# Orders of the side steps given by tables for the first and the last image

### Which function is being tuned?

```python
x = x + conv3x3(gn(x))                        # layer 0
h1 = relu(bn(nin_w @ gn(x)))                  # layer 1
for direction in 4:                           # as read, channels flipped, pixels flipped, both
    dt = softplus(...); B, C = ...; u = silu(causal_conv(in_proj @ h1))
    h[d, n, t] = exp(dt[d, t] * A[d, n]) * h[d, n, t-1] + dt[d, t] * u[d, t] * B[n, t]
    y[d, t] = sum_n h[d, n, t] * C[n, t] + D[d] * u[d, t]
    y *= silu(z)
x = x + relu(bn(nin2_w @ (mean of the four out_proj(y) + h1)))
x = x + x * gate(x)                           # layer 2: means of rows and columns, two short scans
x = x + post_w @ circuit(pre_w @ gn(x))       # layer 3: a 4-qubit circuit on each pixel
```

### Which lines change?

`best_plan` lays the programs "first" and "last". Before, it tried 36 paces (`PACES`, 3.2 to 4.95 us for a unit) without shifts, and took the plan with the shortest modelled length. Now, for these two kinds, it lays one plan at the pace of the middle images (`PACE` 4.74, `WITHIN` 0.3) with a table of shifts for each kind, one number (in half microseconds) for each side step. The tables have five streams for "first" and six for "last". The steps, their engines, the waits that their data need and the programs of the middle images, the set-up and the finish stay; the kinds "begin" and "finish" are laid as before.

```diff
+OTHER_SHIFTS = {
+    "first": [
+        (1977, 2380, 2281, 1996, 2477, 623, -401, -406, -255, -197, 619, 494, 257, 406, 70, -72, -6521, -6502,
...
+    ],
+    "last": [
+        (1, 54, 294, 593, 395, 2084, -4780, -4878, -4552, -4570, -291, -462, -624, -883, 905, 997, 597, 227, 207,
...
+    ],
+}
...
 def best_plan(streams, kind, paces):
+    if kind in OTHER_SHIFTS:
+        return lay(streams, kind, PACE, WITHIN, OTHER_SHIFTS[kind])[0]
     plan, length = min((lay(streams, kind, pace) for pace in paces), key=lambda x: x[1])
```

### What did one profiled run look like?

How to read it: one execution, slowest core, us unless ns; L and a number is a source line. 1 busy time by engine, 2 the same in 40 slices (tenths; PEclk the granted TensorE clock), 3 DMA queues, 4 the chain that set the end, 5 groups by cost and what they waited for, 6 DMA issues and landing times.

```text
span 13693.8 us, 182039 instructions
## 1 busy us (share of the span) xinstructions
PE 11889.6 (87%) x67228; PEld 8271.3 (60%) x67228; DVE 12477.9 (91%) x8406; ACT 11898.3 (87%) x18047; POOL 13045.4 (95%) x3978
## 2 busy tenths in 40 slices
PE   7888888888888888888888888888888888888886
PEld 4566666666666666566666566665666666666654
DVE  7899999999999999999999999999999999999985
ACT  6888888888888888888888888888888888888884
POOL 7999999999999999999999999999999999999995
PEclk8999999999999999999999999999999999999997
DMA  5566566656566666566665665655666656666552
GB/s 191 224 226 228 228 224 230 235 224 229 221 235 232 228 228 226 226 230 233 226 230 221 233 231 226 230 226 226 234 230 225 230 223 230 233 227 228 226 213 115
DMA packets 544698, 3067.83 MB, mean 224 GB/s; under 512 B 60378, under 2 KB 60474, under 8 KB 281538
## 3 DMA queue, kind: packets, MB, share of 16 engines
q1 hardware_dynamic: 543810, 3056.18, 59.1%
HBM read 2990.40 MB, written 48.76 MB: 222 GB/s over the span
## 4 chain that ended last, share of the span: by engine, by line
POOL 33%; PE 22%; issue 16%; ACT 13%; DVE 9%; DMA 4%; POOLq 0%; DVEq 0%; SPq 0%; ACTq 0%
POOL ring L983 24%; PE work L1481 10%; POOL ring L966 8%; PE y_acc L1496 7%; DVE ring L1469 6%; ACT ring L1160 3%; ACT L1000 3%; DMA cb_rows_scratch<-stack 2%; PE y_acc L1481 2%; DVE slot L1455 2%; PE slot L1496 1%; DMA b_rows<-cb_rows_scratch 1%; PE slot L1481 1%; ACT slot L1160 1%; ACT z_t L1069 1%
## 5 line engine op out<-in xcount | busy, mean ns | idle before, releaser
L983 POOL TENSOR_TENSOR ring<-ring,c_rows 128x2048 f32<-128x2048 f32 x2048 | 9297.0, 4548 | 392.6 <-DVE ring L1469 375.4
L1469 DVE TENSOR_TENSOR_SCAN ring<-ring,slot 128x1024 f32<-128x1024 f32 x2560 | 5817.8, 2280 | 218.7 <-PE slot L1496 82.3
L1496 PE MATMUL y_acc<-wk,ring 128*128 128x128 f32 x32768 | 4513.7, 284 | 671.7 <-POOL ring L983 656.5
L1496 PEld LDWEIGHTS y_acc<-wk,ring 128*128 128x128 f32 x32768 | 3984.0, 147 | 1506.1 <-POOL ring L983 850.8
L1469 DVE TENSOR_TENSOR_SCAN ring<-slot,ring 128x1024 f32<-128x1024 f32 x1536 | 3495.0, 2276 | 370.4 <-POOL ring L966 266.4
L966 POOL TENSOR_TENSOR ring<-du,b_rows 128x1024 f32<-128x1024 f32 x1536 | 3634.2, 2369 | 64.7 <-DMA b_rows<-cb_rows_scratch 53.3
L1160 ACT ACTIVATE ring<-dt,a_neg 128x1024 f32<-128x1024 f32 x2560 | 2846.2, 1139 | 19.6 <-PE y_acc L1496 9.8
L1000 ACT ACT_TABLE_LOAD x1883 | 2415.9, 1283 | 33.7
L1455 DVE TENSOR_TENSOR slot<-du,slot 128x1024 f32<-128x1024 f32 x1856 | 2246.1, 1210 | 73.5 <-PE slot L1481 71.4
L1481 PE MATMUL work<-h_new,fused 128*128 128x512 f32 x4096 | 1936.5, 603 | 8.6 <-DVE padded L1334 3.1
L1160 ACT ACTIVATE slot<-dt,a_neg 128x1024 f32<-128x1024 f32 x1536 | 1707.1, 1113 | 240.6 <-DVE ring L1469 230.6
(11 more groups left out here) (178 smaller groups left out, 9934.9 us busy)
## 6 DMA issues: line engine op xcount, KB each, us to landing
c_rows<-cb_rows_scratch SPq DMA_DIRECT2D x2048, 1024.0 KB, 4.7
b_rows<-cb_rows_scratch SPq DMA_DIRECT2D x1536, 512.0 KB, 5.6
x_next<-in_x SPq DMA_DIRECT2D x32, 512.0 KB, 5.6
x_new_scratch<-x_next SPq DMA_DIRECT2D x32, 512.0 KB, 7.8
h_old<-h_new SPq DMA_DIRECT2D x32, 512.0 KB, 7.9
x_old<-x_new_scratch SPq DMA_DIRECT2D x32, 512.0 KB, 10.1
out<-x_old SPq DMA_DIRECT2D x32, 512.0 KB, 7.9
cb_rows_scratch<-stack SPq DMA_DIRECT2D x128, 116.0 KB
```

What stands on the lines that cost most here:

```text
L983: pool.tensor_tensor(pair, pair, c_rows[:, k % CB_BUFS, :, :], ALU.mult).then_inc(prod_ready, 1)
L1469: dve.tensor_tensor_scan(slot, a, b, 0.0, MUL, ADD).then_inc(scan_done, 1)
L1496: ins = pe.matmul(chunk(out_t, j), chunk(x, j), kc("ident"), is_transpose=True, start=start and j % (BANK // P) == 0, stop=stop, skip_grou ...
```

### How long did it take before?

| what | value |
|---|---|
| time, median of 3 runs | 13694.34 us (13693.98 to 13705.42) |
| the profiled execution's own time | 13695.55 us |
| its span in the trace | 13693.8 us |
| GpSimd (POOL) busy | 13045.4 us (95%) |
| VectorE (DVE) busy | 12477.9 us (91%) |
| ScalarE (ACT) busy | 11898.3 us (87%) |
| TensorE (PE) busy | 11889.6 us (87%) |
| first image, by GpSimd's units | about 100 to 520 us |
| middle images | about 520 to 13102 us |
| last image | about 13102 to 13557 us |
| finish | 13557 to 13694 us |

### What was expected?

The prediction took GpSimd to bound the kernel, with only its idle time in the first and last image to win: 13694 - 30 - 5 = 13659 us, in 8 cases of 10 between 13637 and 13684 us.

### Faster or slower?

Run time stayed within half a per cent, down by 0.22%.

| | before | after |
|---|---|---|
| time, median of 12 runs | 13700.82 us (13693.98 to 13707.18) | 13667.54 us (13662.40 to 13682.12) |
| ratio | | 0.9978, 95% interval 0.9970 to 0.9986 |
| the profiled execution's own time | 13695.55 us | 13674.90 us |
| its span in the trace | 13693.8 us | 13673.1 us |
| first image | 410.4 us | 401.6 us |

The kernel is faster by 33.3 us, or 0.24%. The two profiled executions differ by only 20.7 us, as the one of the kernel before is among its faster runs and the one of the changed kernel among its slower; the traces show where the time went, the medians how much it was.

The account below looks back on a forecast made before the run.

Parts of the forecast that it names:

- GpSimd bounds, and only its idle time in two images can be won: Whole kernel: GpSimd's 404.8 us of products and inputs per image stay; only its idle time in 2 of 32 images can fall.
- The waits of the last image come from order, not load: Last image: GpSimd waits 51.1 us for VectorE's scans though the engines have less to do than in a middle image.
- The last image gives 30 us, its waits fall to 15 to 25 us: Last image: scan waits fall from 51.1 to 15 to 25 us, giving back 26 to 36 us, taken as 30.
- dependencies that no order removes: Last image: some waits may come from dependencies between image 30's side steps and the last passes; less gain, no separate chance.
- An order fitted to assumed costs could make the waits longer: Last image: scan waits grow from 51 to 75 us, kernel 13718 us; slower by over 0.2% was given 0.04.
- The first image gives 5 us: First image: 420 us with GpSimd busy 400.8 and 14.3 us of scan waits; 5 us taken as gain.
- The middle images and the finish stay as they are: 30 middle images, set-up and finish: they keep their programs, so no gain was counted there.
- The sum: Whole kernel: 13694 us less 30 for the last image and 5 for the first gives 13659 us.

### Why the time fell, and where the prediction's sizes missed

**The main cause.** The tables put the side steps of the last and the first image at other places in the engines' programs, and GpSimd, the busiest engine, waits less for VectorE's scans. In the first image these waits fell from 14.3 to 4.0 us and the image from 410.4 to 401.6 us. In the last image they fell from 51.1 to 32.4 us and the image from 460.3 to 442.8 us, at the same granted clock of TensorE (0.87) and the same busy time of it (362.3 and 362.0 us). With the last image's table alone the kernel gained 16.2 us, with the first's alone 13.1 us, with both 33.3 us (ratios 0.9987, 0.9990 and 0.9978). With the same pace and window but no tables it lost 19.2 us.

**GpSimd bounds, and only its idle time in two images can be won.** This held. Products cost 4.550 us after and 4.548 before, the counts are the same, and the idle time before products fell by 29.5 us over the run, from 392.6 to 363.1.

**The waits of the last image come from order, not load.** Shown for most of them: laid by the table of shifts that the middle images already had, the last image with the same instructions took 425.9 us and waited 17.6 us for scans, against 460.3 and 51.1 with the old order. One reading on the way was off: the 401.9 us in which the prediction had GpSimd busy in the last image were cut short by the bounds of the stretch. From product to product it is 406.5 us, against 407.5 in a middle image, so it was the other engines that had less to do, not GpSimd. Each engine runs its work in the order of its program, so a side step ahead of a unit's step holds up the whole chain of input, scan and product. The Trainium skill's page PSUM — Partial Sum Buffer, section "Engine vs sequencer instructions", has the queues of ScalarE, VectorE and GpSimd as strict FIFO; the trace agrees, with a scan of the old order held 11.65 us while ScalarE went through silu evictions ahead of the pieces that the scan's input needed.

**The last image gives 30 us, its waits fall to 15 to 25 us.** This step failed in size. It gave 17.5 us in the trace and 20.0 us with the last image's table alone, and the waits for scans stayed at 32.4 and 30.1 us. The prediction took it, without a row that shows it, that the new order would bring the waits near the 10.7 us of a middle image. Of the eight passes of an image, 16 units each, the table won 34.6 us in passes 2, 4 and 6 but made passes 3 and 5 longer by 16.6 us. These are the passes in which the second and the third direction begin and need new operands and a new softplus chain; which step is late there, no run tells.

**What could hold the gain back would be dependencies that no order removes.** They may stand behind some of the 17.6 us that stayed in the best order, but they did not hold this gain back. Passes 3 and 5 take 53.3 and 53.2 us with the middle images' table and 61.0 and 65.2 us with the new one. An order of 425.9 us exists, and the new table doesn't reach it.

**An order fitted to assumed costs could make the waits longer.** The tables did not do so, but such an order was at hand: at the same pace and window without a table, the last image waited 60.5 us for scans and took 483.9 us. The build-time scheduler's own model told these orders apart, though not finely. For the last image it gives 478.6 us for the old order, 495.7 without a table, 446.3 with the new table and 443.3 with the middle images', where the traces have 460.3, 483.9, 442.8 and 425.9: the same ranking, with 3 us between the last two where the chip has 17.

**The first image gives 5 us.** Too small. Three traces with the old order have 410.4, 412.0 and 412.0 us, four with the new one 401.6, 402.5, 402.5 and 404.1, so 8.8 us on the mean. The prediction had 14.3 us of waits for scans there and took 5 us of them; the new table left 4.0 to 6.4 us of them in the four.

**The middle images and the finish stay as they are.** Their programs do, their times don't quite. The second image, into which late work of the first one reaches, took 431.1, 428.0 and 427.1 us behind the old order, and 424.5, 427.0, 427.1 and 430.7 behind the new: 1.4 us less on the mean, which is inside the scatter; the 6.6 us of the first pair of traces would have misled. The finish scatters between 137.2 and 142.8 us over the eight traces. It is longer behind each last image laid by the new table (142.8, 140.0 and 140.1 us) than behind the two with the old order (137.2 both, at a granted clock of 0.64 of full speed; the 142.8 stands at 0.57), with 137.5 to 139.8 us behind the three other orders. So in the traces it hands back 2.8 to 5.6 us of what the last image gains. That was not foreseen. The point at which the first image begins scatters too, from 102.9 to 107.9 us.

**The sum.** Forecast were 35 us, measured 33.3 (interval 19 to 41, worked out from the ratio). The terms from traces are 8.8 for the first image, 1.4 for the second and 17.5 to 20.0 for the last, less the 5.6 to 2.8 us of the finish, so 22 to 27 us: the 30 and the 5 were off in opposite directions, the finish was put at nothing, and the agreement of the sum is partly luck. The 6 to 11 us between these terms and the 33.3 are within the interval and stay unexplained. The forecast time, 13659 us, is 8.5 us short of the measured 13667.5, and 6.5 us of this is the base: the kernel before has a median of 13694.3 us over three runs and 13700.8 over twelve.

**What an order is, as the runs showed it.** The longest wait of the old order, 10.6 us, stood behind one late transposition, that of du, from which ScalarE makes the scan's next input. Put late again in the changed kernel it cost 7.8 us, all in its own pass. Put early in the old order it removed the wait, and still the last image took 10.3 us more in the trace and the kernel 11 us more (interval -1 to 23), since the work that it overtook became late: the next pass grew by 11.0 us. Thus the waits in a list are not sums that can be collected one by one by moving one step each.

### What carries over to other kernels?

Where a steady middle is tuned and the ends are not, compare the ends with the middle pass by pass: an end image that has less to do and takes longer (460 against 419 us, GpSimd's waits 51 against 11) is here a matter of order, and its excess over the middle says where to look and about how much there is to win. Before making an order for an end from nothing, lay it by the middle's own table with the missing steps left out; here that gave 425.9 us, and the table made for the end 442.8. And don't count on the whole excess: of its 41 us the new table won 17.5 and the middle's table 34, as an order that takes waits out of some passes can put others into their neighbours.

### What did the runs show of the hardware?

One program repeated 30 times on the same core does not take one time: of the 232 images 3 to 31 in the eight traces 216 take 417.3, 419.0, 419.8 or 422.2 us, to 0.1 us or so, and an image of each kind stands in every trace. Nor is their order free: behind a 422.2 came a 417.3 in 26 of 28 cases, and behind a 419.0 a 419.8 in all 41, so something is handed from one image to the next. The mean granted clock of TensorE is 0.95 of full speed in the short ones and in the long ones, so the mean doesn't tell them apart. Two neighbours in the trace before:

```profile
2620.90:3038.30 417.40, 369.72 (x2100) 257.10 (x2100) 389.06 (x258) 370.95 (x563) 407.50 (x125) 0.95 0.61 229
3038.30:3460.50 422.20, 370.18 (x2100) 259.39 (x2100) 388.80 (x258) 372.62 (x568) 407.63 (x125) 0.95 0.60 227
```

It may be that the short stretches at 1.2 GHz in place of 2.4 GHz fall on other steps; that was not tried. With up to 4.9 us between two images of one program, images 3 to 31, whose program is the same in all eight kernels, take 12148.4 to 12166.3 us together, a scatter of 18 us and more than the first image's whole term.

In the finish, where TensorE has one short burst after another and waits between them, the clock fell to the lower level (0.50 from 13600 to 13650 us in the trace before, with TensorE busy 24.8 of the 50 us), and the loss can be read off directly: 232 matmuls busy 76.8 us at a mean granted clock of 0.64 and 82.4 us at 0.57, with 5.6 us more for the finish. In all eight traces the finish is TensorE's busy time plus 60.3 to 60.5 us. The Trainium skill's page TensorE: Matmul & The Clock Gate, section "What's actually happening", has a clock gate with two levels that depend on how busy TensorE has been of late; by it, the finish would be the slowest stretch of the run for TensorE, and the trace agrees, with 0.64 and 0.57 against 0.88 in the set-up, 0.87 in the last image and 0.95 in the middle images.
